# Two duo pieces to a round in a bilinear-interaction kernel: 28 of 32 rounds folded by DMA instead of 24

**Profiler page.** How to read it: one execution, slowest core, us unless ns; L and a number is a source line. 1 busy time by engine, 2 the same in 40 slices (tenths; PEclk the granted TensorE clock), 3 DMA queues, 4 the chain that set the end, 5 groups by cost and what they waited for, 6 DMA issues and landing times.

```text
span 886.0 us, 10279 instructions
## 1 busy us (share of the span) xinstructions
PE 777.8 (88%) x3816; PEld 287.5 (32%) x3816; DVE 592.1 (67%) x512; ACT 195.8 (22%) x333; POOL 587.7 (66%) x609
## 2 busy tenths in 40 slices
PE   0468748988978999999978999999978999999999
PEld 0123213332323333333323333333323333333333
DVE  0245627977866576788877576788877666789960
ACT  1222211121222122221222232221221222220002
POOL 6777777477787757677777757677787767651100
PEclk9968969999999999999999999999999999999999
DMA  4514559889897768889898768889898678888840
GB/s 140 185 50 97 121 109 226 197 186 217 183 230 175 161 150 185 184 189 234 178 232 198 151 157 185 178 194 235 178 233 203 136 167 179 181 177 174 165 84 1
DMA packets 40329, 150.65 MB, mean 170 GB/s; under 512 B 11284, under 2 KB 11668, under 8 KB 28248
## 3 DMA queue, kind: packets, MB, share of 16 engines
q0 software_dynamic: 29776, 114.33, 64.2%
q1 hardware_dynamic: 10504, 35.67, 11.5%
HBM read 52.43 MB, written 0.01 MB: 59 GB/s over the span
## 4 chain that ended last, share of the span: by engine, by line
PE 50%; POOL 27%; issue 13%; DMA 9%; DVE 1%; ACT 0%; POOLq 0%; DVEq 0%
PE main_ps L334 26%; POOL emb L235 23%; PE z_ps L359 10%; PE x_ps L390 8%; DMA prod<-prod 8%; POOL prod L247 4%; PE main_ps L390 2%; PE x_ps L314 2%; DVE prod L423 1%; DMA emb<-in_tbl,idx 1%; PE main_ps L335 0%; DMA idx<-in_ids 0%; ACT e_t L446 0%; ACT y_sb L479 0%; POOLq L232 0%
## 5 line engine op out<-in xcount | busy, mean ns | idle before, releaser
L423 DVE TENSOR_TENSOR prod<-main_ps,quad_t 128x1024 f32<-128x1024 f32 x448 | 521.5, 1217 | 171.8 <-PE main_ps L335 171.4
L235 POOL DMA_INDIRECT emb<-in_tbl,idx x512 | 495.7, 968 | 176.9 <-issue 148.8
L334 PE MATMUL main_ps<-e_t,w_sb 64*128 64x512 f32 x1024 | 490.7, 619 | 4.1 <-ACT e_t L446 4.1
L335 PE MATMUL main_ps<-e_t,w_sb 64*128 64x512 f32 x1024 | 490.6, 619 | 0.0
L334 PEld LDWEIGHTS main_ps<-e_t,w_sb 64*128 64x128 f32 x1024 | 186.2, 192 | 262.5 <-issue 188.4
L359 PE MATMUL z_ps<-prod,const_sb 128*32 128x512 f32 x1304 | 167.6, 607 | 60.5 <-DMA prod<-prod 56.1
L335 PEld LDWEIGHTS main_ps<-e_t,w_sb 64*128 64x128 f32 x1024 | 186.2, 192 | 0.0
L247 POOL DMA_DIRECT2D prod<-prod x93 | 92.0, 993 | 79.8 <-DVE prod L423 75.3
L423 DVE TENSOR_TENSOR prod<-main_ps,e_t 128x1024 f32<-128x1024 f32 x64 | 78.0, 1219 | 93.3 <-PE main_ps L335 93.2
L457 ACT ACTIVATE quad_t<-x_ps 32x512 f32<-32x512 f32 x224 | 131.2, 586 | 2.6
L446 ACT ACTIVATE e_t<-x_ps 128x512 f32<-128x512 f32 x64 | 38.2, 597 | 405.3 <-PE x_ps L314 405.2
(11 more groups left out here) (11 smaller groups left out, 24.3 us busy)
## 6 DMA issues: line engine op xcount, KB each, us to landing
prod<-prod POOLq DMA_DIRECT2D x93, 1024.0 KB, 9.4
w_sb<-in_w SPq DMA_DIRECT2D x65, 512.0 KB, 7.2
emb<-in_tbl,idx POOLq DMA_INDIRECT x512
w_sb<-in_w SPq DMA_DIRECT2D x1, 1024.0 KB, 12.1
z_sb<-in_ctx SPq DMA_DIRECT2D x64, 2.0 KB
idx<-in_ids SPq DMA_DIRECT2D x1, 192.0 KB, 9.7
const_sb<-in_const SPq DMA_DIRECT2D x1, 125.0 KB, 2.0
idx<-in_ids SPq DMA_DIRECT2D x1, 64.0 KB, 1.9
```

Source lines behind the costliest of these rows:

```text
L235: pool.indirect_dma_start(out=emb[:, n % G_SLOTS, s, odd * EMBED:(odd + 1) * EMBED], out_offset=None, in_=tables[f], in_offset=bass.Indire ...
L334: nc.tensor.matmul(main_ps[:, slot, :], w_sb[LOW, u % W_SLOTS, :], even[LOW, 0, :], start=True, stop=True)
L335: nc.tensor.matmul(main_ps[:, slot + 1, :], w_sb[UP, u % W_SLOTS, :], odd[UP, 0, :], start=True, stop=True)\
L423: nc.vector.tensor_tensor(prod[:, s:s + 2, :], main_ps[:, slot:slot + 2, :], e_q, ALU.mult)\
```

**Old kernel.**

| what | value |
|---|---|
| time, median of 3 runs (lowest to highest) | 888.38 us (884.09 to 888.83) |
| the profiled execution, its span | 887.79 us, 886.0 us |
| TensorE (PE) busy | 777.8 us, 88% |
| VectorE (DVE) busy | 592.1 us, 67% |
| GpSimd (POOL) busy | 587.7 us, 66% |
| ScalarE (ACT) busy | 195.8 us, 22% |
| folds (`prod<-prod`) issued, median to landing | 93, 9.4 us |
| chain that ended last | PE 50%, POOL 27%, issue 13%, DMA 9%, DVE 1% |

**Task.**

```python
e = stack([tbl_f[ids[:, f]] for f in range(32)], axis=1)      # 2048 x 32 x 64
# L0: one 64 x 64 matrix for each of the 496 pairs of fields i < j
pw  = einsum('bpi,pij->bpj', e[:, ids_x, :], w)
z   = einsum('bpj,bpj->bp', pw, e[:, ids_y, :])               # 2048 x 496
h = concatenate([z, dense_ctx], axis=1)                       # 2048 x 512
h = maximum(h @ W_top1 + b_top1, 0.0)
h = maximum(h @ W_top2 + b_top2, 0.0)
y = h @ W_top3                                                # 2048 x 1
```

**Patch.** The order of the pieces is another. Before, each "duo" piece stood beside a "low" piece, but for one round; a round that holds any "duo" piece is not folded, which were rounds 0, 1, 3, 6, 10, 15, 21 and 23 of each tile. Now two "duo" pieces share a round, which leaves four such rounds, 1, 6, 15 and 25; the other 28 hold "low" pieces only and are folded. Round 0 is now made of pieces of duos 13 and 12 against quad 7, where it was a piece of duos 14 and 15 and one of duo 13. The number of units, their matmuls and VectorE's work stay as they are.

```diff
 def order_pieces():
     pieces = []
     for m in range(DUOS - 1, 1, -1):
-        if m % 2 == 0:
-            pieces.append(("duo", m, m + 1))
         pieces += [("low", m, q) for q in range(QUADS - 1, m // 2, -1)]
-    pieces.insert(len(pieces) - 2, ("duo", 0, 1))
-    return pieces + [("low", m, q) for q in range(QUADS - 1, 0, -1) for m in (1, 0)]
+    pieces += [("low", m, q) for q in range(QUADS - 1, 0, -1) for m in (1, 0)]
+    for a in range(0, DUOS, 4):
+        there = next(k for k, p in enumerate(pieces) if p[1] == a)
+        there += there % 2
+        pieces[there:there] = [("duo", a + 2, a + 3), ("duo", a, a + 1)]
+    return pieces
```

**Forecast.** GpSimd's chain was taken to bound mid-tile to the next start, TensorE the first half of a tile, gathers the first tile's start. 6.9 us less against 3.9 and 2.6 more gave 888 us, 8 in 10 between 880 and 897.

**Outcome.** Slower: a run takes 1.3% more time than it did.

The changed kernel is slower: 898.28 us median of 10 runs (895.72 to 902.52), against 887.91 us (882.99 to 890.06) before. The ratio is 1.0126, with a 95% interval of 1.0102 to 1.015, so about 11 us were lost.

The account below looks back on a forecast made before the run.

Parts of the forecast that it names:

- TensorE saves 0.86 us per fold where it is the limit, eight times: First half of tiles and last tile: added folds shorten TensorE's reductions, 8 x 0.86 = 6.9 us less.
- Each passage between tiles costs 1.30 us of GpSimd: At three passages between tiles, one more fold stands in GpSimd's chain: 3 x 1.30 = 3.9 us more.
- Two more folds among the first tile's gathers cost 2.6 us: Start of first tile, bound by gathers: two more folds among them, 2 x 1.30 = 2.6 us more.
- What was left out of the first tile: First tile: only two more folds among the gathers were counted, 2.6 us; no shift of gathers between rounds.
- What was left out of the end: End of the kernel: no added loss was counted; the last tile was only to save one more fold's 0.86 us.
- The folds as a whole come out even, about 0.4 us less: Whole kernel: four more folds per tile, savings and costs netting about 0.4 us less, 888 us.
- The strongest way to slower: crowded transfers in the steady part, 895 to 905 us: Folds' transfers crowd each other: 1.4 us per added fold, half the savings lost, about 905; a third, 895. Slower: 0.30.

**Why the prediction was wrong.**

The forecast was 888 us, 880 to 897, with no clear change the likeliest. The kernel took 898.28 us, 1.26% more than before.

**The main cause.** Most of the 11 us came from the new order of the pieces, by two side effects, not from the folds that it was made for. (A fold is a DMA, issued by GpSimd, that halves the matmuls of a round's reduction on TensorE; GpSimd also issues the gathers, which fetch the embeddings of two fields, a duo, and some of them must wait until TensorE has transposed an earlier duo.) With both effects taken out and all 109 folds left in, the kernel took 889.95 us, 0.33% above the kernel before in place of 1.26%. The first effect: in tile 0, the first of the four batch tiles, every group of gathers that had stood in round 12 or later moved one round earlier, ahead of folds in GpSimd's queue, since duo 5 was first needed in unit 48 and no more in unit 49. This alone, put into the old kernel with its old pieces and 93 folds, took it from 886.57 to 897.48 us; taken out of the changed kernel it brought 898.28 down to 893.14 us. The second: a round of duo pieces at 25 put four context rows into the last quarter of z, which are loaded behind its copy at the very end. With that round at 23 the kernel took 893.11 us.

**The terms of the sum, one by one.**

- *TensorE saves 0.86 us per fold where it is the limit, eight times.* Right. From round 1 of tile 1 to round 26 of tile 3, where seven of the eight lie, the changed kernel gained 6.0 us on the old one, in steps of 0.86 us.
- *Each passage between tiles costs 1.30 us of GpSimd.* Near, but too small: the two passages in that stretch cost 1.7 and 1.9 us. With the savings the changed kernel ended the stretch 2.5 us nearer to the old one than it had begun (9.6 us behind, then 7.2), where these terms give 3.4 us.
- *Two more folds among the first tile's gathers cost 2.6 us.* Right in size: at round 4 the changed kernel was 2.4 us late, which is GpSimd's own delay (round 4's fold at 97.01 and not 94.58). With the new order and only 93 folds, those of rounds 0 and 3 left out, it was 0.1 us late there.
- *What was left out of the first tile.* This is the step that failed. The forecast counted only the folds' issue time there. It took the gathers' place among the rounds as given, though it hangs on each duo's first use, which the new order moves. Between rounds 12 and 16 of tile 0 this and the added folds cost 7.3 us; with the gathers put back in their rounds the same stretch cost 1.5 us. Most of it is plain order: four more gathers, 5.15 us, between the end of GpSimd's wait and round 16's fold. The rest goes round: GpSimd waits for a transposition, the transposition stands behind a reduction, and the reduction waits for a fold that stands behind GpSimd's wait. In the old kernel with the shift alone GpSimd's two waits became 6.96 and 11.79 us, from 2.62 and 3.69 us.
- *What was left out of the end.* Also a failed step: nothing was counted. It cost 2.85 us of wait and 1.76 us of slower matmuls (22.56 against 20.80 us), 4.6 us.
- *The folds as a whole come out even, about 0.4 us less.* Wrong, by about 4 us: with both side effects out, 109 folds took 889.95 us and 93 folds 886.08 us. In the later tiles the folds paid as forecast or better: the profiled execution with 109 was 10.5 us behind the one with 93 at the start of tile 1, and 6.0 us at the end. The extra came in tile 0, where one fold took 16.75 us to land and GpSimd's longest wait for a transposition was 11.3 us against 5.5 us.
- *The strongest way to slower: crowded transfers in the steady part, 895 to 905 us.* The time fell in that range by luck, for it did not come that way. The wait for folds between 240 and 830 us rose from 28.1 to 33.8 us, tile 0's last rounds among it in both, and the terms of that part came out within 1 us. A slow transfer did hurt in tile 0, with both side effects taken out. The upper figure is also no sum of its parts: 888 us with 16 x 1.4 us (the mean of a wait for a fold before, once for each added fold) and half of the savings, 3.4 us, is 914 us and not 905, and with a third of that it is about 897 us.

In "Perfetto Trace Analysis", section "Tensor Engine Instruction (MATMUL, LD_WEIGHTS)", the Trainium skill says that ScalarE, VectorE and GpSimd are strict FIFO. GpSimd's timeline agrees: in the changed kernel round 16's fold left only after the eight gathers ahead of it, 9.83 us after the wait had ended.

What stays open: why the gathers' shift costs 9 to 11 us in the old kernel and 4 to 5 us in the changed one. The traces show where they part. In the old kernel with the shift, round 13's reduction waited 6.09 us for its fold and the granted clock was 0.54 in the 6.7 us behind it; in the changed kernel it waited 1.24 us. Two differences go with that and were not tested apart: duo 4's transposition, for which the gathers ahead of this fold wait, stands at unit 59 in the old order and 56 in the new, and the changed kernel had already lost 3.3 us by then. Which fold of tile 0 feeds the loop most was not run by itself either.

**What to carry to other kernels.**

When a change reorders work, recompute everything that is derived from the order (first uses, when loads are asked for, which part of the output comes last) and compare it with the old, before adding up instructions: here one unit's shift in a derived place cost the old kernel 9 to 11 us, more than all 16 folds moved. In a queue that serves two purposes, look for entries that wait for another engine ahead of entries that the same engine waits for; here it was paid in the first tile alone: behind it the old kernel with the shift stayed 10 to 11 us late to the end. And give the last piece of work no load that only starts when it ends.

**What the runs showed of the hardware.**

- An idle 2.85 us of TensorE at the end cost a further 1.76 us: the granted clock was 0.64 on average in the next 4.8 us, and 1.00 from then on. With no idle time there it was 1.00 in the first 5 us of these layers. In tile 0 of the old kernel with the shift alone, a wait of 6.09 us was followed by a granted clock of 0.54 over 6.7 us.
- Folding by DMA costs the issuing engine about as much as a gather: 1.30 us from the fold's start to the next gather's, and 1.25 us from one gather to the next. The transfer of 1 MB took a median of 9.4 us to land before the change, 7.4 to 11.1 us in the chain of the changed kernel, and once 16.75 us, in tile 0 of the kernel with both side effects taken out and 109 folds.
